# A gated cross-attention and expert block: where VectorE matches rows to weights, SyncE's ready word, and who loads the first rows

## The edit

- `match` becomes `match_weights` (first three operations) and `match_rows` (the last). In a pass they stand between the x copy and the h product, `match_weights` at j = 2 and 6, `match_rows` at j = 3 and 7, for the same tiles as before.
- `w_next` for expert e announces expert e+2: it waits for the weights of e+2 and adds one to `w_ready`, ahead of the load of e+6; two words go out before the first.
- The first eight x loads move from ScalarE's list (in the shared expert, tile 14) to SyncE's, behind the first weight loads and ahead of the wait for `dve_tab`, with the same waits in front.

```diff
-            def w_next(i, j, load=True):
-
-                eng.wait_ge(w_loaded[j], i * 16 + 16)
-                eng.nop().then_inc(w_ready, 1)
+            def w_next(i, j, load=True, ready=True):
+
+                if ready:
+                    eng.wait_ge(w_loaded[(j + 2) % NSLOT], i * 16 + (16 + 16 * ((j + 2) // NSLOT)))
+                    eng.nop().then_inc(w_ready, 1)
                 if load:
...
+            eng.wait_ge(dve_rows, 1)
+            eng.wait_ge(padded, 16 * (E // 8 + 1))
+            for j in range(4):
+                eng.wait_ge(scattered[j], 16 * K8 * TT // 4)
+            for j in range(U):
+                first = eng.value_load(TAB[0:1, RT.start + j:RT.start + j + 1], min_val=0, max_val=E * REGION)
+                eng.dma_start(XG[j], dispatch[ds(first, P), :]).then_inc(xg_loaded[j], 16)
+
             eng.wait_ge(dve_tab, 1)
+            for j in range(2):
+                eng.wait_ge(w_loaded[j], 16)
+                eng.nop().then_inc(w_ready, 1)
...
-                w_next(E // NSLOT - 1, j, j + LEAD < NSLOT)
+                w_next(E // NSLOT - 1, j, j + LEAD < NSLOT, j + 2 < NSLOT)
...
-                if i == TT - 2:
-                    eng.wait_ge(dve_rows, 1)
-                    eng.wait_ge(padded, 16 * (E // 8 + 1))
-                    for j in range(4):
-                        eng.wait_ge(scattered[j], 16 * K8 * TT // 4)
-                    for j in range(U):
-                        load(j, slice(RT.start + j, RT.start + j + 1))
                 sh_evac(i)
...
-            def match(t, b, loaded, out_before, stored_before, links):
+            def match_weights(t, b, loaded, out_before, links):
...
                 eng.tensor_reduce(FOUND[b], PICK, AX.X, ALU.add).then_inc(e_mlink, 1)
+
+            def match_rows(t, b, stored_before, links):
+
                 eng.wait_ge(e_mlink, links + 3)
...
-            match(0, 0, 16, None, None, 0)
+            match_weights(0, 0, 16, None, 0)
+            match_rows(0, 0, None, 0)
...
                     xt_evac(m + (3 + j), (3 + j) % 2)
+                    if j == 2:
+                        match_weights(m + 4, 1, m * 2 + 16, None if first_time else m, m // 4 * 3 + 3)
+                    if j == 3:
+                        match_rows(m + 4, 1, None if first_time else m * 4, m // 4 * 3 + 3)
+                    if j == 6:
+                        match_weights(m + 8, 0, m * 2 + 32, m + 4, m // 4 * 3 + 6)
+                    if j == 7:
+                        match_rows(m + 8, 0, m * 4 + 16, m // 4 * 3 + 6)
                     eng.wait_ge(e_t2, m + (1 + j))
                     h_split(m + (2 + j), j % 2, m * 2 + (5 + 2 * j))
-                    if j == 1:
-                        match(m + 4, 1, m * 2 + 16, None if first_time else m, None if first_time else m * 4, m // 4 * 3 + 3)
-                    if j == 5:
-                        match(m + 8, 0, m * 2 + 32, m + 4, m * 4 + 16, m // 4 * 3 + 6)
```

## What the kernel has to compute

```python
x = x + tanh(g_xattn) * attention(layernorm(x), ctx, ctx, w_q, w_k, w_v, w_o)   # 16 heads of 16
h = layernorm(x)
scores = sigmoid(h @ gate_w.T)               # 64 experts; choice by scores + bias,
                                             # 4 of 8 groups, then 8 experts of a row
rw = weights of the 8, normalised, times 2.5
routed = sum over e of rw[:, e] * (silu(h @ Wg[e].T) * (h @ Wu[e].T)) @ Wd[e].T
shared = (silu(h @ Sg.T) * (h @ Su.T)) @ Sd.T      # inner width 352; that of an expert 176
x = x + tanh(g_ffn) * (routed + shared)
```

## Baseline

| | us |
|---|---|
| median of three runs (1188.23 to 1201.75) | 1194.36 |
| the profiled execution | 1191.47 |
| its span in the trace | 1189.6 |
| of this TensorE busy with matmuls | 1012.8 |
| VectorE / ScalarE / GpSimd busy | 790.9 / 720.0 / 504.0 |
| mean granted clock of TensorE, share of 2.4 GHz | 0.947 |

### Its profile

One profiled execution on the slowest core, in us unless ns is written; L12 is line 12 of the kernel. 1 busy time (PEld: TensorE's weight loads), 2 busy tenths in 40 slices (PEclk: granted clock), 3 DMA queues, 4 the chain that ended last, 5 costly groups with the idle time before them and its releaser, 6 DMA issues.

```text
span 1189.6 us, 26073 instructions
## 1 busy us (share of the span) xinstructions
PE 1012.8 (85%) x7315; PEld 520.4 (44%) x7316; DVE 790.9 (66%) x2275; ACT 720.0 (61%) x1151; POOL 504.0 (42%) x518
## 2 busy tenths in 40 slices
PE   4777799999989999999958667899888899988945
PEld 2455111122222222222236445676666677666733
DVE  2979112259987988699868954666665666666646
ACT  2556499988879879888924323555555555555500
POOL 3024025555567766666721721444333443434400
PEclk9999699999999999999979976999999999999987
DMA  9999668898877776566560222766878564575488
GB/s 240 213 225 292 209 165 255 257 257 253 252 219 232 229 223 201 174 192 191 180 250 16 108 64 60 227 221 199 258 235 261 180 204 149 166 258 174 121 324 338
DMA packets 124869, 245.99 MB, mean 207 GB/s; under 512 B 16048, under 2 KB 78896, under 8 KB 122416
## 3 DMA queue, kind: packets, MB, share of 16 engines
q1 hardware_dynamic: 76704, 158.65, 42.1%
q0 software_dynamic: 22752, 61.07, 18.3%
q10 hardware_dynamic: 25344, 25.42, 7.7%
HBM read 201.33 MB, written 94.23 MB: 248 GB/s over the span
## 4 chain that ended last, share of the span: by engine, by line
PE 45%; DVE 27%; issue 10%; DMA 7%; ACT 5%; SPq 3%; ACTq 2%; DVEq 1%; POOLq 0%
PE SP L754 21%; PE PVB L754 11%; PE M L754 7%; DMA expert_rows<-QT 3%; ACT PR L649 3%; DMA KT<-expert_rows 2%; PE PVB L953 2%; DVE SCR L1300 2%; PE SP L818 1%; PE SP L1079 1%; DVE VA L1628 1%; DMA VA<-dispatch_rows 1%; ACTq L677 1%; DVE KT L1169 1%; DVE rs L1160 1%
## 5 line engine op out<-in xcount | busy, mean ns | idle before, releaser
L649 ACT ACTIVATE PR<-SP 128x1024 f32<-128x1024 f32 (+1 forms) x416 | 405.9, 1021 | 67.7 <-PE SP L754 62.4
L554 POOL DMA_INDIRECT expert_rows<-QT x168 | 162.6, 968 | 280.8 <-ACT QT L713 268.8
L754 PE MATMUL SP<-KT,VA 128*128 (+1 forms) x1218 | 210.4, 312 | 54.1 <-DVE VA L1628 23.4
L754 PE MATMUL SP<-QT,KT 98*128 98x512 bf16 (+1 forms) x832 | 242.2, 391 | 9.2 <-issue 5.9
L754 PE MATMUL PVB<-PR,VA 128*32 128x512 f32 (+1 forms) x1664 | 225.4, 614 | 0.1
L703 ACT ACTIVATE VA<-SP 128x176 f32<-128x176 f32 x170 | 53.9, 317 | 190.4 <-PE SP L754 190.4
L754 PEld LDWEIGHTS SP<-QT,KT 98*128 98x128 bf16 (+1 forms) x832 | 53.8, 100 | 254.1 <-ACT PR L649 225.7
L527 POOL DMA_INDIRECT dispatch_rows<-SCR,IDX x128 | 127.4, 995 | 84.0 <-DVE IDX L1407 45.2
L754 PEld LDWEIGHTS SP<-KT,VA 128*128 128x128 bf16 (+1 forms) x1218 | 115.3, 99 | 104.2 <-issue 58.4
L533 POOL TENSOR_TENSOR WST<-WST 128x608 bf16<-128x608 f32 x72 | 97.6, 1359 | 110.2 <-DMA WST<-weight_parts 110.1
L754 PE MATMUL M<-KT,VA 88*128 x1008 | 139.1, 273 | 0.0
(11 more groups left out here) (312 smaller groups left out, 1233.0 us busy)
## 6 DMA issues: line engine op xcount, KB each, us to landing
KT<-weight_parts SPq DMA_DIRECT2D x66, 608.0 KB, 5.1
VA<-dispatch_rows ACTq DMA_DIRECT2D x176, 141.0 KB, 2.2
WST<-in_w SPq DMA_DIRECT2D x72, 304.0 KB
ACC<-in_w SPq DMA_DIRECT2D x60, 304.0 KB, 3.1
weight_parts<-in_w POOLq DMA_DIRECT2D x4, 3952.0 KB, 53.8
WST<-weight_parts SPq DMA_DIRECT2D x72, 152.0 KB
weight_parts<-WST SPq DMA_DIRECT2D x72, 152.0 KB, 3.6
ACC<-weight_parts SPq DMA_DIRECT2D x60, 152.0 KB, 4.0
```

Source lines behind the costliest of these rows:

```text
L554: eng.indirect_dma_start(out=slabs, out_offset=bass.IndirectOffsetOnAxis(ap=DEST[j // 4][:, j % 4:j % 4 + 1], axis=0), in_=YB[j % 4], in_o ...
L649: eng.activation(PRv[0:r, n % 3, 2 * p:2 * p + 2, :], SP4[0:r, 1024 * p:1024 * p + 1024].rearrange("p (h q) -> p h q", h=2), ACT.Exp).then ...
L754: return eng.matmul(o, l, r, start=start, stop=stop, **kw)
```

## A guess before measuring

TensorE's pace was taken to bound the tile loop, disturbed by waits. -29.4 - 14.7 + 8.4 + 2 = -33.7 there and -10 ahead made -43.7, from 1191.47 to 1147.8 (1150.7 as median); forecast 1150, range 1137 to 1170.

## On the chip

Faster: a run takes 3.1% less time than it did.

| | before | changed |
|---|---|---|
| median of four runs, us | 1196.01 (1188.23 to 1201.75) | 1158.17 (1149.41 to 1161.72) |
| the profiled execution, us | 1191.47 | 1156.84 |
| its span, us | 1189.6 | 1155.0 |

The ratio is 0.9685 (95% interval 0.9621 to 0.9749), so 37.8 us or 3.2% by the medians. 1150 was forecast, within 1137 to 1170.

What follows compares the result with a forecast made beforehand.

Steps and rivals of the forecast that it cites:

- rival E: End of shared expert: moving the first eight x loads gives nothing, costing 10 us of gain; 1158, chance 0.02.
- part 3: End of shared expert: first eight x loads on SyncE gain 10 us, 7.4 of idle and about 3 of clock.
- part 1: Tile loop: match in two pieces removes 29.4 us of x copy stalls; 8.4 at h and 2 for x rows return.
- gone: Match's fourth operation: its 0.4 us wait for old rows' stores disappears, as it comes some 2.7 us later.
- part 2: Tile loop: with the sooner ready word all 20 of TensorE's waits for it go, 14.7 us.
- So nothing: SyncE's queue after the sooner ready word: nothing is late next, as expert weights land in 6.4 us at most.
- rival D: Tile loop: x rows land later, each match waits for them ahead of h; slower than before, 1215, chance 0.03.
- which stays: Pass boundaries: the loop's own branch and register work remains, 20 x 0.98 = 19.6 us.
- A: Tile loop: ScalarE becomes the pace, 0.1 us over 167 tiles, 17 us; 1166, chance 0.10.
- B: Tile loop: each match costs h its full 0.75 us, 23 us more; 1173, chance 0.07.
- C: Tile loop: ready word gets no earlier because weights are late, 14.7 us back; 1165, chance 0.06.

Runs made afterwards that it cites:

- e3: Kernel before with only the first eight x loads moved to SyncE; ratio to before 0.9924, loop 397.24 us.
- e1: Kernel before with only the match split in two pieces and moved; ratio to before 0.9841, loop 373.14 us.
- e6: Changed kernel with the three match operations one tile later (j = 3 and 7), the fourth behind h of the same tile; ratio to before 0.9631, loop 359.95 us.
- e8: Changed kernel with the three match operations back behind h at j = 1 and 5, the fourth in the gap at j = 3 and 7; ratio 0.9676, loop 369.66 us.
- e5: Changed kernel with all four match operations unsplit in one gap ahead of h, j = 2 and 6; ratio to before 0.9777, loop 380.14 us.
- e2: Kernel before with only the sooner ready word (`w_next` for e+2); ratio to before 0.9989, loop 393.69 us.
- e11: Kernel of e6 but with the ready word as in the kernel before; ratio to before 0.9694, loop 370.46 us.
- e12: Same kernel as e6 again, five rounds beside e13; ratio to before 0.9595, loop 362.20 us.
- e4: Kernel before with all three parts, that is the changed kernel again, on the chip of the single edits; ratio to before 0.9670, loop 366.90 us.
- e13: Changed kernel again, five rounds beside e12; ratio to before 0.9657, loop 368.72 us.
- e10: Changed kernel with TensorE reading the packed word of each pass twice, one value unused; ratio to before 0.9839, loop 384.77 us.
- e7: Changed kernel with the transposes of a pass's first tile ahead of TensorE's read of the packed word; ratio to before 0.9609, loop 366.53 us.

## Review

### Why the prediction was right, and where it was not

The time was within the range, and partly because two errors ran against each other. From the profiled 1191.47 the sum gave 1147.8, and 1156.84 was measured: 9.0 more, of which 4.9 lie in the loop and 4.2 ahead of the changed code. The number alone could not have told why: 1158.17 is also what rival E had named. By its own steps:

1. **The first x loads (part 3): -10, measured -10.3** (e3: -10.4). Each piece came as worked out: wait 1.11, clock kept over the short pauses and down behind the one of 2.54, SyncE's loads at 701.36 to 709.8 (697 to 705 forecast, in an execution that is 4.2 us later here) and no wait for them. The issue time of eight small DMAs stood on the path of TensorE, and taking it away was worth all of it. The Trainium skill, page "DMA: Bandwidth & Descriptors", section "Issuing engines are not separate DMA queues", calls that time usually small beside the transfer; by it rival E would have been right. Here it was not small: about 1.0 us for each load beside some 2.2 to its landing. TensorE idled 8.49 us behind 7.90 us of issue, and e3 gave 7.4 of it back and the clock with it.

2. **The match (part 1): -29.4 + 8.4 + 2 = -19, measured -24.7** alone (e1). The cost of 0.2 at h for each of 42 matches was nothing: j3 and j7, where it would show, have 2.00. (The 2.09 of j6 stands in e6 too, where no match stands near it.) The operations overlap at their ends: the h product starts at 937.84, 0.54 behind the end of the copy, where 0.75 was counted against a gap of 0.57. So they fit. And the reason was wrong in part: what was needed most was not the gap but the parting from the wait for stores (24.0 alone, the gap 13.6 alone; e8, e5). That wait was in the prediction, as a 0.4 that would be "gone"; it carried more than the move did.

3. **The ready word (part 2): -14.7, measured -4.2** alone (e2) and -4.9 beside the match. This is the term that was mis-sized. The working took 20 waits at 0.54 + 0.2 each. Of e1's 18, three lie at boundaries, whose interval did not shrink without them, 8 under j1, 3, 4, 5 and 7 (6.2 us over 2.00) and 7 under j2 and j6 (4.8 us): 11.0 to be had. Against e1 the changed kernel gave back 5.0 of them at j3 and j7 through late x rows (0.8 to 5.8), and 1.8 at the boundaries (24.7 to 26.5): 11.0 - 5.0 - 1.8 = 4.2, of 4.1 measured (373.14 - 369.01). "So nothing" was the answer given to what is late next; I had asked it of the weights alone (they landed in time for TensorE), and not of x rows, though their landing in the earlier trace rows was at hand and rival D named them. With the match one tile later the word is worth 8 to 10.5 (e11).

4. **The boundary: "which stays", measured 3.34 in place of 2.96.** 26.5 in place of 19.6 us over 20. The packed word's read takes 0.45 on the mean in place of 0.34 and starts 0.62 in place of 0.49 behind gate/up, and the transposes behind it start 1.63 after gate/up in place of 1.31. It came with the match (medians: e1 3.36, e2 2.93) and is smaller where the three operations stand behind h (e8 3.06); e5 with 3.19, e6 with 3.20 and e12 with 3.23 lie between. A guess is that TensorE's queue ran ahead of the matmuls while they waited for the old match, and now comes to the boundary with less lead; no run shows that. Why the first read of a pass is slow and e10's second read, at 0.30, is not, stays open.

5. **Sum.** In the loop -33.7 was forecast and -28.8, -31.0 and -29.1 measured (the changed kernel, e4, e13). The match gave 6 more, the ready word 10 less. Of the rivals, A (ScalarE) did not show: intervals are 2.00. B fell with the 2.00 at j3 and j7. Of C the sign is there and the price is not: SyncE waited 6.2 us for weights (5.1 before), and TensorE 0.2 for the word. E fell with e3. D is the one that is there, though at a few places of 42 and for 5.8 us, not at every match.

### What to carry to other kernels

Part an operation that waits from the ones behind and beside it on a busy engine first (24 us here); then try the rest in more than one place, since a place can be cheap for one reason and dear for another (e8, e6). Before a wait is counted as a gain, look at where each of its places lies (another wait or a serial piece may cover it) and ask of every load of the loop, not only of the one concerned, whether it still lands in time when the tiles follow faster. Issuing DMAs is work of the engine that does it: an engine that idles is the place for it.

### What the runs showed of the hardware that I had not expected

- TensorE's queue reads a word from a table in 0.30 us, and in 0.45 when the read is the first of a pass in the changed kernel (0.40 and more in 13 of 20 passes, 3 of 20 before). One more read and its register work adds 0.65 to a pass though its parts are 0.30 and 0.16 (e10), and transposes put ahead of it hide nothing (e7).
- The clock: after pauses of 1.11 us down products still ran at 2.4 GHz (1.48), after 2.54 and 2.73 gate/up ran at 1.2 GHz (1.94 and 1.97 for what takes 1.06). The stall of 2.73 in the loop thus cost 4.5. But in e10 gate/up ran at 1.2 GHz (1.86) after pauses of only 1.18 and 0.22 with a few products between them, and in e13 the stall near 856 us was 2.43 and the clock stayed up. So the length of a pause alone does not say whether the clock falls:
```profile
855.31 0.42 PE L958 MATMUL PVB<-identb,VA 128*88 128x128 bf16 x4 [2.43 <-DVE VA L1641]
...
856.45 1.06 PE L759 MATMUL SP<-KT,VA 128*128 x6
```

- The time from issue to landing of the loop's x loads was 2.2 us at the median before, 2.8 in the changed kernel and 3.0 in e6, but it does not follow the speed of the loop: it was 2.7 in e2, whose loop is 393.69. What stands out is a stretch. Of the eleven loads that the changed kernel issues from 825 to 850 us, up to where the DMA engines are full, the three whose landing the trace has took 4.2 to 5.7. The Trainium skill, page "DMA: Bandwidth & Descriptors", section "Anatomy of one DMA — SWDGE (gpsimd) path", gives a fixed part of about 2.0 us for a DMA whatever its size, there for GpSimd's queue; the shortest x load here, 141 KB and issued by ScalarE, takes 2.0 to 2.1 with its movement, so the trace agrees roughly, and its fixed part is rather below 2.0.
